# Splitting and loading first only the form of q and k that the row maxima use, in the first batch

## Chip, cores and metric

One NeuronCore of a Trainium2 chip runs the whole program. The metric is the device time of one execution in microseconds (us); smaller is better. The core has a matrix engine (TensorE, PE in the profile), a vector engine (VectorE, DVE), a scalar engine (ScalarE, ACT), GpSimd (POOL) and a queue engine (SyncE, SP) that here only issues DMAs. Each executes its own instruction list in order and waits on semaphores.

## What is computed

The input x has 8 batches of 512 rows and 128 columns, in float32. Cut to what matters:

```
x = x + layernorm(attention(layernorm(x)))
x = x + layernorm(ffn(layernorm(x)))

attention(x): q = x Wq; latent = (x Wk + x Wv) Wdown; k = latent Wup_k; v = latent Wup_v
    16 heads of 8 columns; scores = (q k^T / sqrt(128)) * exp(-0.01 |t - s|)
    out = softmax(scores) v; return out Wo
ffn(x): (silu(x Wg^T) * (x Wu^T)) Wd^T, weights of integers times 1/127, 384 hidden
```

## The kernel before

The decay exp(-0.01|t-s|) is a product of exp(-0.01t) and exp(0.01s) on one side of the diagonal and of the reverse factors on the other. So q and k each exist in two forms: q or k times either row of `grow`. The forms have numbers QA, QB, KB, KA = 0, 1, 2, 3. Each form is split into three bfloat16 parts, so that bfloat16 matmuls over 48 rows (six products of parts, eight columns of a head) give the accuracy of float32. The split (`split`, L280 to L287) is: "form" (multiply), "first" (cast to bfloat16), "rest" (subtract), "second" (cast), "third" (subtract and cast). Half 0 is q with both its forms side by side, half 1 is k, so each of these ten instructions works on 128 x 1024 elements.

The parts then go to DRAM (`qk_rows`, twelve DMAs by `parts_out`, L316) and come back in operand layout (`q_op`, `k_op`, by `group_in`, L324) in four groups g of four heads; a group is four DMAs, each with both forms.

Two kinds of work read the operands. The row maxima (`row_scores` on PE, L465, then `maximum` on DVE, L746) need form A of q and form A of k alone; a tile is one matmul to a 128 x 512 bank and one DVE pass, 16 tiles to a group. The maxima of a group are transposed (job "maxT"), split in two bfloat16 rows (`neg_max`, L766, L768) and written by four small DMAs into two spare rows of q_op (`maxima_in`, L305). The scores themselves (`scores` on PE, L431 to L440; DVE fixes the diagonal block, L735; `shift` on PE adds the last part, L451; ACT takes the exponential, L624; `weighted` multiplies by v, L476) need both forms and the maxima.

The program is a sequence of phases p = -2 to 8, each with 32 slots n. Attention of batch b runs in phase p = b, eight slots to a head group; the projections and the split of batch b in phase b - 2, its operand loads, v and first maxima in phase b - 1, the layer's rest in b + 1. Maxima run LEAD = 14 slots ahead of the scores, two tiles to a slot, so 28 tiles of batch 0 lie in slots 18 to 31 of phase -1. Small matmul jobs (PRE, NEXT, ATT, POST: a slot, a name, a number) share the bank `work`; each waits until the one before was read. Jobs of phase p = -1 before: v at 6.5, xT at 7.5, q at 9, k at 15, maxT of group 0 at 25.5.

Phases -2 and -1 and the weights' preparation are the prologue. There the split of batch 0 runs on DVE and ACT; from batch 1 on it runs on POOL. POOL also raises the variances to -1/2 (L873). x of batch b + 2 is loaded by `x_load` (L330), which waits for the transposes (xT) of the batch before. The FFN weights are dequantised on DVE, transposed on PE (`turn_weights`, L501) and copied by ACT before phase 0 begins (`turned_copied`). `warm` issues matmuls of constants, 128 x 256, whose results nobody reads (L488).

SP's list in the prologue: loads of inputs; x of batch 1; twelve spills; then (p = -1) wait for all spills, groups 0 and 1, x of batch 2, maxima of group 0, groups 2 and 3, twelve spills of batch 1; then (p = 0) wait for these, group 0 of batch 1, maxima of group 1, group 1 of batch 1, maxima of group 2, groups 2 and 3, maxima of group 3, spills of batch 2, maxima of the next batch's group 0.

Of the kernel before, what the change touches and what calls it, by code (L numbers as in the profile page):

```python
# [70 lines left out]
WARM = {"v": 6, "xT": 3, "q": 3, "k": 0}  # L71
FILL = {31: 2, 0: 2}

# [11 lines left out]
def jobs(p):  # L85

    pre, nxt, att, post = runs(p)
    return sorted(((PRE if pre else ()) + (NEXT if nxt else ()) + (ATT if att else ()) + (POST if post else ())),
                  key=lambda job: job[0])
# [28 lines left out]
def max_tiles(p, n):  # L118

    g, first = (n + LEAD) // GS, (n + LEAD) % GS * MAX_TILES  # L120
    _, nxt, att, _ = runs(p)
    if not (nxt if g >= NG else att):
        return g, ()
    return g, range(first, first + MAX_TILES)
# [8 lines left out]
def sandwich(nc, x, w_q, w_k, w_v, w_o, w_dkv, w_uk, w_uv, w_gate, w_up, w_down, out):  # L133
    with ExitStack() as ctx:
# [92 lines left out]
        part2_ready, part3_ready = sem("part2_ready"), sem("part3_ready")  # L227
        root_ready = [sem(f"root_ready_{n}") for n in ("x", "y", "x1", "f")]
# [44 lines left out]

        def split(eng, ops, j, step, half):
# [15 lines left out]
        def sync_phase(sp, p, par):  # L290
# [17 lines left out]
            def parts_out(half, part):  # L308

                wait(sp, (part1_ready, part2_ready, part3_ready)[part], 2 * j + half + 1)  # L310
                of_part = [row for row, q in enumerate((Q_PART, K_PART)[half]) if q == part]
                step = of_part[1] - of_part[0] if len(of_part) > 1 else 1
                for form in (2 * half, 2 * half + 1):
                    src = parts[:, part:part + 1, form, :].broadcast_to([P, len(of_part), S])
                    dst = spill[par, form].rearrange("(n d) (h t) -> (d h) n t", n=len(Q_PART), h=H)
                    sp.dma_start(dst[:, of_part[0]:of_part[-1] + 1:step, :], src).then_inc(spilled[half], 16)  # L316
# [20 lines left out]
            if p == -2:  # L337
                x_load(1)
                for part in range(3):
                    parts_out(0, part)  # L340
                    parts_out(1, part)
                return
            if p == -1:
                for half in range(2):
                    wait(sp, spilled[half], 16 * DMAS_OUT)
                group_in(0)
                group_in(1)
                x_load(2)
                maxima_in(4)
                group_in(2)  # L350
                group_in(3)
                for part in range(3):
                    parts_out(0, part)
                    parts_out(1, part)
                return
            if pre and p > 0:
                x_load(j)
            if load:
                wait(sp, shifted, SLOTS * p)
                for half in range(2):  # L360
                    wait(sp, spilled[half], 16 * DMAS_OUT * (p + 2))
                group_in(0)
            if att:
# [20 lines left out]
        def _(sp):  # L384
# [26 lines left out]
            for half in range(2):  # L411
                sp.wait_ge(spilled[half], 16 * DMAS_OUT * B)


        def pe_phase(pe, p, par):
# [3 lines left out]
            def scores(n):  # L419

                g, kt, pair = n // GS, n % GS // 2, n % 2
                if n % GS == 0:
# [32 lines left out]
            def row_scores(n, tile):  # L455
# [3 lines left out]
                for i in tiles[tile:tile + 1]:  # L459
                    if i == 0:  # L460
# [34 lines left out]

            def turn_weights():
# [13 lines left out]
            def job(kind, i):  # L510
# [7 lines left out]
                if kind == "xT":  # L518
                    pe.wait_ge(normed[0], 2 * (j + 1))
                    mm = turn(lambda t: xn[:, t, :])  # L520
                elif kind in "qk":
# [31 lines left out]
            if p == -2:  # L553
                warm(WARM["v"])
            if p == 0:
                pe.wait_ge(op_ones, 16 * 6)
                pe.wait_ge(turned_copied, 3)
            if att:
                scores(0)
            row_scores(0, 0)  # L560
            for n in range(SLOTS):

                fill(n - .25)
                row_scores(n, 1)
                fill(n)
# [6 lines left out]
                for kind, i in jobs_of(p, n):  # L572
                    job(kind, i)
                    if p == -2:
                        warm(WARM[kind])
# [3 lines left out]
                if p == -1 and n == 8:  # L579
# [3 lines left out]
                for kind, i in jobs_of(p, n + .5):  # L583
                    job(kind, i)
                    if p == -2:
                        warm(WARM[kind])

        @block.tensor
        def _(pe):

            pe.wait_ge(ident_ready, 1)
            pe.wait_ge(filler_set, 1)
            pe.wait_ge(sum_ready, 1)
            pe.transpose(score[:, 0, 0, 0:D], wkv[:, 0, :], ident[:]).then_inc(fold_done, 1)
            pe.wait_ge(fold_copied, 1)
            pe.matmul(score[0:DL, 0, 1, 0:D], wd_sb[:], wkv_sum_t, start=True, stop=True).then_inc(fold_done, 1)
            pe.wait_ge(fold_copied, 2)
            for i in range(2):
                mm = pe.matmul(score[:, 0, 0, D * i:D * i + D], lat_t[:], wup[:, i, :], start=True, stop=True)
            mm.then_inc(fold_done, 1)  # L600
            pe.wait_ge(fold_copied, 4)
# [3 lines left out]
        def act_phase(act, p, par):  # L605
            pre, load, att, post = runs(p)
            j, nxt = p + 2, 1 - par

            def cast(step, half):

                f = slice(2 * half, 2 * half + 2)
                if step == "first":
                    act.wait_ge(form_ready, 2 * j + half + 1)
                    wait(act, spilled[half], 16 * DMAS_OUT * j)
                    nc.scalar.copy(parts[:, 0, f, :], forms[:, f, :]).then_inc(part1_ready, 1)
                else:
                    act.wait_ge(rest1_ready, 2 * j + half + 1)
                    nc.scalar.copy(parts[:, 1, f, :], forms[:, f, :]).then_inc(part2_ready, 1)

            for n in range(SLOTS):  # L620
# [42 lines left out]
                if p == -2:  # L663
                    for slot, step, half in PARTS:
                        if slot == n and step in ("first", "second"):
                            cast(step, half)
                if p == -1 and n == 15:
# [6 lines left out]
        def _(act):  # L674
# [11 lines left out]
            ins.then_inc(fold_copied, 1)  # L686
            act.wait_ge(fold_done, 3)
# [4 lines left out]
            act_phase(act, -2, 0)  # L692
# [283 lines left out]
```

## Time and profile before

| | us |
|---|---|
| median of 3 runs | 642.32 (642.03 to 643.09) |
| the profiled execution | 642.48 |
| its span, first to last instruction | 640.3 |
| mean granted TensorE clock over the span | 0.932 of full |

Times in the trace count from the start of the span. The profiled execution is 2.2 us longer than its span. PE is busy 86% of the span, DVE 81%, ACT 55%, POOL 45%. Matmuls are pipelined and their ends are modelled, so a busy PE is not PE at its peak.

### The profile page before, as it was taken

To read this page: it belongs to the slowest core of one execution; us is meant where nothing else is said; L and a number is where in the kernel's file an instruction comes from. 1 tells how busy PE (TensorE), PEld (TensorE's weight loads), DVE (VectorE), ACT (ScalarE), POOL (GpSimd) and SP (SyncE) were. 2 spreads that over 40 slices of the span, in tenths; PEclk is the share of its full clock that TensorE was granted. 3 is DMA by queue.
4 is the path that set the end of the run, shared out by engine and by line. 5 is a ranking of instruction groups with operands and counts; after the bars stand their busy time and mean duration, and the time that the engine had idled before them with its cause. 6 is when DMAs were issued, how large, how long until landed. Compare 5 with 4: busy or idle time off the path is not lost.

```text
span 640.3 us, 11749 instructions
## 1 busy us (share of the span) xinstructions
PE 551.8 (86%) x4116; PEld 219.2 (34%) x4116; DVE 520.0 (81%) x1786; ACT 351.9 (55%) x440; POOL 286.1 (45%) x294
## 2 busy tenths in 40 slices
PE   4388798799998999999999999899988999899875
PEld 2122232243343333343344334333333334232343
DVE  3669589998899988988899989998889888884334
ACT  2411366565656665566556665567656655647611
POOL 5073137036744577445924674457632422314131
PEclk9665899998999999988999899999999999969978
DMA  3657734534153325334254414432523400100000
GB/s 97 203 109 193 204 86 135 143 71 100 52 166 100 76 60 193 90 68 100 84 164 103 101 57 160 110 72 60 191 69 69 100 2 3 34 3 19 1 16 16
DMA packets 54266, 58.94 MB, mean 92 GB/s; under 512 B 6592, under 2 KB 41472, under 8 KB 54208
## 3 DMA queue, kind: packets, MB, share of 16 engines
q1 hardware_dynamic: 53648, 56.36, 33.4%
q0 software_dynamic: 560, 1.84, 1.0%
q8 instruction: 32, 0.52, 0.3%
q14 instruction: 26, 0.21, 0.1%
HBM read 30.26 MB, written 27.26 MB: 90 GB/s over the span
## 4 chain that ended last, share of the span: by engine, by line
PE 58%; DVE 26%; issue 3%; ACT 3%; SPq 3%; DMA 1%; POOL 1%; DVEq 0%; POOLq 0%
PE o_acc L476 17%; DVE max_junk L746 15%; PE rowscore L465 11%; PE work L544 7%; PE work L548 4%; PE work L507 3%; PE score L451 3%; PE work L523 2%; DVE score L735 2%; PE score L436 2%; PE score L431 2%; PE work L538 2%; DVE hid L790 2%; SPq L316 1%; DVE stats L706 1%
## 5 line engine op out<-in xcount | busy, mean ns | idle before, releaser
L746 DVE CUSTOM_DVE_ANT_0 max_junk<-rowscore,fix_row 128x512 bf16<-128x512 f32 x512 | 335.4, 684 | 46.7 <-PE rowscore L465 43.6
L624 ACT ACTIVATE probs<-score 128x1024 f32<-128x1024 f32 x256 | 262.0, 1023 | 177.2 <-PE score L451 174.3
L465 PE MATMUL rowscore<-k_op,q_op 48*128 48x512 bf16 x512 | 161.8, 408 | 33.5 <-DVE row_max L746 32.3
L873 POOL TENSOR_TENSOR rstd<-rstd,minus_half 128x4 f32<-128x4 f32 x32 | 32.6, 1020 | 258.1 <-DVE rstd L728 258.1
L476 PE MATMUL o_acc<-probs,v_op 128*32 128x512 f32 x1024 | 143.4, 634 | 1.1 <-ACT probs L624 1.1
L735 DVE TENSOR_TENSOR score<-score,fix_key 128x256 f32<-128x256 f32 x256 | 108.9, 425 | 11.5 <-PE score L440 11.3
L465 PEld LDWEIGHTS rowscore<-k_op,q_op 48*128 48x128 bf16 x512 | 39.9, 93 | 198.3 <-DVE row_max L746 156.2
L451 PE MATMUL score<-q_op,shift_rows 50*128 50x128 bf16 x512 | 69.7, 228 | 1.6 <-DVE score L735 1.5
L440 PE MATMUL score<-q_op,k_op 48*128 48x128 bf16 x512 | 68.4, 223 | 0.0
L431 PE MATMUL score<-q_op,k_op 50*128 50x256 bf16 (+2 forms) x384 | 63.3, 278 | 3.5 <-DMA q_op<-neg_max 3.3
L436 PE MATMUL score<-q_op,k_op 50*128 50x256 bf16 (+2 forms) x384 | 62.5, 278 | 0.0
L544 PE MATMUL work<-x1n_t,wffn 128*128 128x512 f32 x84 | 47.3, 645 | 4.4 <-DVE hid L790 3.9
L900 POOL TENSOR_TENSOR th<-th,gates 128x512 f32<-128x512 f32 x21 | 26.8, 1276 | 48.6 <-ACT th L658 48.6
L280 POOL TENSOR_TENSOR forms<-qk,grow 128x1024 f32<-128x1024 f32 x14 | 33.0, 2356 | 33.5 <-ACT qk L640 26.8
L746 DVE DVE_READ_ACCUMULATOR2_ANT row_max<- 128x1 f32 x512 | 41.5, 81 | 0.0
L451 PEld LDWEIGHTS score<-q_op,shift_rows 50*128 50x128 bf16 x512 | 25.3, 94 | 43.7 <-DVE score L735 36.6
L440 PEld LDWEIGHTS score<-q_op,k_op 48*128 48x128 bf16 x512 | 30.5, 97 | 1.3 <-issue 0.2
L284 POOL TENSOR_TENSOR forms<-forms,parts 128x1024 f32<-128x1024 f32 x14 | 29.9, 2134 | 0.7
L287 POOL TENSOR_TENSOR parts<-forms,parts 128x1024 bf16<-128x1024 f32 x14 | 29.6, 2130 | 0.0
L476 PEld LDWEIGHTS o_acc<-probs,v_op 128*32 128x32 f32 x1024 | 20.4, 109 | 23.9 <-issue 19.4
L548 PE MATMUL work<-wffn,hid 128*128 128x128 f32 x168 | 26.2, 292 | 2.3 <-DVE attn L757 1.7
L902 POOL TENSOR_TENSOR th<-th,gates 128x512 f32<-128x512 f32 x21 | 26.7, 1273 | 1.6
(123 smaller groups left out, 598.9 us busy)
## 6 DMA issues: line engine op xcount, KB each, us to landing
qk_rows<-parts SPq DMA_DIRECT2D x32, 384.0 KB, 3.3
q_op<-qk_rows SPq DMA_DIRECT2D x64, 192.0 KB, 3.7
k_op<-qk_rows SPq DMA_DIRECT2D x64, 192.0 KB, 4.6
qk_rows<-parts SPq DMA_DIRECT2D x32, 256.0 KB, 3.6
qk_rows<-parts SPq DMA_DIRECT2D x32, 128.0 KB, 2.8
x_in<-L_attn_x SPq DMA_DIRECT2D x8, 256.0 KB, 2.8
q_op<-neg_max SPq DMA_DIRECT2D x128, 4.0 KB
x_res<-L_attn_x SPq DMA_DIRECT2D x8, 256.0 KB, 4.8
```

Source lines behind the costliest of these rows:

```text
L280: ops.tensor_tensor(forms[:, f, :], qk[:, half:half + 1, :].broadcast_to([P, 2, S]), grow[:], ALU.mult).then_inc(form_ready, 1)
L431: pe.matmul(score[:, n % 2, e, after], k_op[par][rows, KEY_A, h, keys], q_op[par][rows, FORM_A, h, after], start=True, stop=True, skip_gro ...
L436: pe.matmul(score[:, n % 2, e, before], k_op[par][rows, KEY_B, h, keys], q_op[par][rows, FORM_B, h, before], start=True, stop=True, skip_g ...
L440: mm = pe.matmul(score[:, n % 2, e, keys], k_op[par][rows, KEY_A, h, keys], q_op[par][rows, FORM_A, h, keys], start=True, stop=False, skip ...
L451: mm = pe.matmul(score[:, n % 2, e, keys], shift_rows[rows, :], q_op[par][rows, FORM_A, 2 * g + pair, keys], start=False, stop=True, skip_ ...
L465: pe.matmul(rowscore[:, e, :], q_op[batch][rows, FORM_A, h, P * qt:P * qt + P], k_op[batch][rows, KEY_A, h, :], start=True, stop=True).the ...
L476: mm = pe.matmul(o_acc[32 * i:32 * i + 32, :], v[:, kt, g * HG + i, :], probs[:, (n + i // 2) % 4, i % 2, :], start=kt == 0, stop=kt == T - 1)
L544: mm = pe.matmul(ffn_bank(p, kind, i), wffn[:, 0 if kind == "gate" else 1, i, :], x1n_t[:], start=True, stop=True)
L548: mm = pe.matmul(ffn_bank(p, kind, i), hid[:, k, P * i:P * i + P], wffn[:, 2, k, :], start=k == 0, stop=k == J - 1)
L624: nc.scalar.activation(probs[:, n % 4], score[:, n % 2], ACT.Exp, scale=SCORE_SCALE).then_inc(exp_done, 1)
L735: nc.vector.tensor_tensor(block_, block_, fix_key[:, None, :].broadcast_to([P, 2, P]), ALU.mult).then_inc(fixed, 1)
L746: nc.vector.tensor_tensor_reduce(out=max_junk[:, e, :], in0=rowscore[:, e, :], in1=fix_row[:, first:first + S], scale=1.0, scalar=-3.0e38, ...
```

## The change

In batch 0 the forms QA and KA (FIRST_FORM) are made, split, written and loaded first, with semaphores of their own; QB and KB (LATER_FORM) follow. All DVE, ACT and DMA instructions of that split are halved in size and doubled in number. `form_in` loads one form of a group (four DMAs of half size). In phase -1 the maxima start at slot 0 instead of 18, and the jobs stand at xT 9, q 11, k 12.5, v 10, maxT 8; the weights' dequantising and transposing move from the head of the phase and slot 8 to slot 13. x of batch 0 is normalised before the decay's rows are clamped, its transposes go before the last fold of the weights (`fold_up`); x of batch 1 is normalised within the split of the later forms. Constant matmuls are added: 12 and 2 in the weights' fold, 36 after the split's matmuls, two in each of the 14 slots with maxima (`keep_warm`), 14 ahead of the first scores. SP's list becomes: six first spills, groups 0 and 1 of the first forms, six later spills, x of batch 2, later forms of groups 0 and 1, group 2, maxima of group 0, group 3; then (p = 0) maxima of group 1, the twelve spills of batch 1, groups 0 and 1 of batch 1, maxima of group 2 and on as before. POOL clears v_op after the first normalisation rather than before.

```
-WARM = {"v": 6, "xT": 3, "q": 3, "k": 0}
+WARM = {"sum": 12, "down": 2, "xT": 4, "up": 2, "q": 2, "k": 4, "split": 36, "tile": 2, "score": 14}
+PRE_0 = ((9, "xT", 0), (11, "q", 0), (12.5, "k", 0))
+NEXT_0 = ((10, "v", 0), (8, "maxT", 4))
+TILES_0 = 0
+WEIGHTS_0 = 13
 def max_tiles(p, n):
+    if p == -1:
+        ahead = n - TILES_0
+        return NG + max(ahead, 0) // GS, range(ahead % GS * MAX_TILES, ahead % GS * MAX_TILES + MAX_TILES) if 0 <= ahead < LEAD else ()
 sync_phase:
+            def form_in(g, ahead):
+                for half, op in enumerate((q_op[nxt], k_op[nxt])):
+                    f = (FIRST_FORM if ahead else LATER_FORM)[half]
+                    for e in range(2):
+                        first = (PAIRS * e + 2 * g) * S
+                        sp.dma_start(op[side(e, ROWS), f % 2, 2 * g:2 * g + 2, :].rearrange("p h t -> p (h t)"),
+                                     spill[nxt, f, :, first:first + 2 * S]).then_inc(first_in[g] if ahead else operands_in[g], 16)
             if p == -2:
                 x_load(1)
-                for part in range(3):
-                    parts_out(0, part)
-                    parts_out(1, part)
+                for half, part in ((0, 0), (0, 1), (0, 2), (1, 0), (1, 1), (1, 2)):
+                    first_out(half, part)
                 return
             if p == -1:
+                sp.wait_ge(first_spilled, 16 * DMAS_OUT)
+                form_in(0, True)
+                form_in(1, True)
+                for half, part in ((0, 0), (0, 1), (0, 2), (1, 0), (1, 1), (1, 2)):
+                    later_out(half, part)
+                x_load(2)
                 for half in range(2):
-                    wait(sp, spilled[half], 16 * DMAS_OUT)
-                group_in(0)
-                group_in(1)
-                x_load(2)
+                    sp.wait_ge(spilled[half], spilled_by(0))
+                form_in(0, False)
+                form_in(1, False)
+                group_in(2)
                 maxima_in(4)
-                group_in(2)
                 group_in(3)
-                for part in range(3):
-                    parts_out(0, part)
-                    parts_out(1, part)
                 return
+            if p == 0:
+                maxima_in(1)
+                for half in range(2):
+                    for part in range(3):
+                        parts_out(half, part, 1)
             if load:
...
-            if att:
+            if att and p > 0:
                 maxima_in(1)
 pe_phase:
             if p == -2:
-                warm(WARM["v"])
+                for _, kind, i in jobs(p):
+                    warm(WARM[kind])
+                    job(kind, i)
+                    if kind == "xT":
+                        warm(WARM["up"])
+                        fold_up()
+                warm(WARM["split"])
+                return
             if p == 0:
                 pe.wait_ge(op_ones, 16 * 6)
                 pe.wait_ge(turned_copied, 3)
+                for _ in range(WARM["score"]):
+                    pe.matmul(score[:, 0, 0, 0:2 * P], filler[:, 0:P], filler[:, 0:2 * P], start=True, stop=True)
...
+                if p == -1 and n < LEAD:
+                    keep_warm(n)
 dve_phase:
+            if p == -2:
+                dve.wait_ge(x_loaded, 16)
+                norm_sums(x_in, 0)
+                norm_moments(0, 0)
+                dve.wait_ge(kv_loaded, 16 * 6)
+                nc.vector.tensor_tensor(wkv[:, 0, :], wkv[:, 0, :], wkv[:, 1, :], ALU.add).then_inc(sum_ready, 1)
+                norm_apply(x_in, xn, 0, 0)
...
+                order = ("form", 0), ("rest", 0), ("form", 1), ("third", 0), ("rest", 1), ("third", 1)
+                for step, half in order:
+                    first_split(dve, nc.vector, step, half, True)
+                first_split(dve, nc.vector, "form", 0, False)
+                first_split(dve, nc.vector, "form", 1, False)
+                dve.wait_ge(x_loaded, 16 * 2)
+                norm_sums(x_in, 0)
+                norm_moments(0, 1)
+                first_split(dve, nc.vector, "rest", 0, False)
+                first_split(dve, nc.vector, "rest", 1, False)
+                norm_apply(x_in, xn, 0, 1)
+                first_split(dve, nc.vector, "third", 0, False)
+                first_split(dve, nc.vector, "third", 1, False)
+                return
```

## Rows read from the trace of the kernel before

**Rows 1.** The page: the span; a load's size (issue count, KB each, us to landing).

```profile
span 640.3 us, 11749 instructions
...
q_op<-qk_rows SPq DMA_DIRECT2D x64, 192.0 KB, 3.7
```

**Rows 2.** Timeline of ACT: start us, us, what, count, idle before and releaser.

```profile
17.57 1.05 ACT L615 CAST parts<-forms 128x1024 bf16<-128x1024 f32 x1 [1.29 <-DVE forms L280]
...
58.53 1.02 ACT L624 ACTIVATE probs<-score 128x1024 f32<-128x1024 f32 x1 [19.87 <-PE score L451]
...
74.15 1.03 ACT L624 ACTIVATE probs<-score 128x1024 f32<-128x1024 f32 x1
...
80.04 1.02 ACT L624 ACTIVATE probs<-score 128x1024 f32<-128x1024 f32 x1
...
96.12 1.03 ACT L624 ACTIVATE probs<-score 128x1024 f32<-128x1024 f32 x1
```

**Rows 3.** Timeline of DVE in the prologue.

```profile
5.52 0.29 DVE L858 TENSOR_TENSOR hid<-hid 128x128 f32<-128x128 f32 x1 [4.14 <-DMA attn<-L_attn_W_q]
...
7.83 0.86 DVE L706 BATCH_NORM_STATS2 stats<-x_in 128x6 f32<-128x128 f32 x4
...
16.31 1.23 DVE L280 TENSOR_TENSOR forms<-qk,grow 128x1024 f32<-128x1024 f32 x1 [4.57 <-ACT qk L640]
...
37.25 0.69 DVE L746 CUSTOM_DVE_ANT_0 max_junk<-rowscore,fix_row 128x512 bf16<-128x512 f32 x1 [6.98 <-PE rowscore L465]
...
37.86 0.69 DVE L746 CUSTOM_DVE_ANT_0 max_junk<-rowscore,fix_row 128x512 bf16<-128x512 f32 x1
```

**Rows 4.** Timeline of PE, prologue and the scores' start in slot 8.

```profile
9.55 1.46 PE L488 MATMUL rowscore<-filler 128*128 128x256 bf16 x6 [0.59 <-ACT wkv_full L691]
...
13.58 2.07 PE L523 MATMUL work<-xn_t,wq_sb 128*128 128x512 f32 x2
...
30.41 1.09 PE L507 MATMUL work<-ident,x_in 128*128 128x128 f32 x4 [10.10 <-DVE x_in L714]
31.29 1.49 PE L501 MATMUL score<-ident,hid 128*128 128x128 f32 x6
...
35.77 1.12 PE L523 MATMUL work<-xn_t,wkv_full 128*128 128x512 f32 x2 [0.68 <-ACT qk L640]
...
42.81 1.22 PE L465 MATMUL rowscore<-k_op,q_op 48*128 48x512 bf16 x2 [0.18 <-DVE row_max L746]
...
56.48 0.47 PE L431 MATMUL score<-q_op,k_op 50*128 50x384 bf16 x1
...
77.29 0.50 PE L431 MATMUL score<-q_op,k_op 50*128 50x384 bf16 x2 [3.28 <-DMA q_op<-neg_max]
```

**Rows 5.** Timeline of SP: the issuing of DMAs (start, us of issuing, count).

```profile
18.64 10.16 SPq L316 DMA_DIRECT2D qk_rows<-parts  x12
30.47 0.80 SPq L324 DMA_DIRECT2D q_op<-qk_rows  x2
...
55.24 10.12 SPq L316 DMA_DIRECT2D qk_rows<-parts  x12
70.38 0.79 SPq L324 DMA_DIRECT2D q_op<-qk_rows  x2
...
72.16 2.16 SPq L305 DMA_DIRECT2D q_op<-neg_max  x4
```

**Rows 6.** Windows: stretch, PE, PEld, DVE, ACT, POOL busy, granted clock, DMA share, GB/s.

```profile
35.00:38.00 3.00, 1.54 (x5) 0.40 (x4) 0.75 (x3) 1.66 (x4) 2.16 (x1) 1.00 1.08 208
38.00:65.00 27.00, 23.15 (x70) 5.35 (x72) 24.38 (x82) 3.73 (x5) 16.66 (x13) 0.51 0.57 145
75.00:82.00 7.00, 4.71 (x24) 1.68 (x24) 2.16 (x6) 1.79 (x3) 0.00 (x0) 0.56 0.54 120
```

**Rows 7.** Timeline of POOL: first and last of batch 1's ten split instructions.

```profile
35.84 2.35 POOL L280 TENSOR_TENSOR forms<-qk,grow 128x1024 f32<-128x1024 f32 x1 [6.73 <-issue]
...
49.04 4.21 POOL L287 TENSOR_TENSOR parts<-forms,parts 128x1024 bf16<-128x1024 f32 x2
```

More of the change, by code:

```diff
@@ L360, in sync_phase @@
                 for half in range(2):
-                    wait(sp, spilled[half], 16 * DMAS_OUT * (p + 2))
+                    sp.wait_ge(spilled[half], spilled_by(p + 1))
                 group_in(0)
-            if att:
+            if att and p > 0:
                 maxima_in(1)
@@ L494, in fill, with keep_warm, fold_up @@
                     keep_busy(FILL[n], work[:])
+            def keep_warm(n):
+                for _ in range(WARM["tile"]):
+                    pe.matmul(score[:, 0, 0, 0:2 * P], filler[:, 0:P], filler[:, 0:2 * P], start=True, stop=True)
+            def fold_up():
+                pe.wait_ge(fold_copied, 3)
+                for i in range(2):
+                    mm = pe.matmul(score[:, 0, 0, D * i:D * i + D], lat_t[:], wup[:, i, :], start=True, stop=True)
+                mm.then_inc(fold_done, 1)
             def turn_weights():
@@ L520, in job @@
                     mm = turn(lambda t: xn[:, t, :])
+                elif p == -2 and kind == "k":
+                    pe.wait_ge(fold_copied, 4)
+                    mm = pe.matmul(work[:], wkv_full[:, 0, :], xn_t[0][:], start=True, stop=True)
                 elif kind in "qk":
@@ L557, in pe_phase @@
                 pe.wait_ge(turned_copied, 3)
+                for _ in range(WARM["score"]):
+                    pe.matmul(score[:, 0, 0, 0:2 * P], filler[:, 0:P], filler[:, 0:2 * P], start=True, stop=True)
             if att:
@@ L592, in _ @@
             pe.wait_ge(filler_set, 1)
+            for _ in range(WARM["sum"]):
+                pe.matmul(rowscore[:, 0, 0:2 * P], filler[:, 0:P], filler[:, 0:2 * P], start=True, stop=True)
             pe.wait_ge(sum_ready, 1)
             pe.transpose(score[:, 0, 0, 0:D], wkv[:, 0, :], ident[:]).then_inc(fold_done, 1)
+            for _ in range(WARM["down"]):
+                pe.matmul(rowscore[:, 0, 0:2 * P], filler[:, 0:P], filler[:, 0:2 * P], start=True, stop=True)
             pe.wait_ge(fold_copied, 1)
@@ L597, in _ @@
             pe.wait_ge(fold_copied, 2)
[L598 to L601, printed above, removed]
             over_phases(pe_phase)(pe)
@@ L607, in act_phase @@
             j, nxt = p + 2, 1 - par
[L609 to L618, printed above, removed]
             for n in range(SLOTS):
@@ L662, in act_phase @@
                         nc.scalar.copy(yn[:, i, :], ffn_bank(p, kind, i)).then_inc(job_read, 1)
[L663 to L667, printed above, removed]
+                if p == -1 and n == WEIGHTS_0:
                     for m in range(3):
@@ L825, in dve_phase @@
                     fix(n)
-                events(n)
-                if p == -2:
-                    for slot, step, half in PARTS:
-                        if slot == n and step in ("form", "rest", "third"):
-                            split(dve, nc.vector, j, step, half)
-                    if p == -1 and n == 19:
-                        dve.wait_ge(fix_ready, 1)
+                if p == -1 and n == WEIGHTS_0:
+                    dve.wait_ge(w_loaded, 16 * 4)
+                    for m in range(3):
+                        nc.vector.tensor_scalar(w_raw[:, m, :].rearrange("p (j d) -> p j d", j=J), w_int[m], DEQUANT,
+                                                0.5 if m == 2 else 1.0, ALU.mult, ALU.mult).then_inc(dequantised, 1)
+                events(n)
                 maximum(n, 0)
@@ L836, in dve_phase @@
                 events(n + .5)
-                if pre and not att and n == X_APPLY:
-                    norm_apply(x_in, xn, 0, j)
                 if ends(p) and n == Y_APPLY:
```

108 lines of the change are left out of this document (79 added, 29 removed).

## The prediction

> **What bounds the kernel now.** I began with the span and the busy shares, but they average over stages. All edits lie in the prologue and in the order of SP's list up to phase 0; from phase 1 on the program is the same. So the question is by how much phase 0 ends earlier, and I read the timelines of each engine up to 100 us. ACT's is the quickest to read: its exponentials are the beat of the attention phases. The first comes at 58.53, after a wait of 19.87 for the scores [rows 2]; nothing of the 640.3 us [rows 1] before it is attention. Backwards from there: the first scores are issued at 56.48 [rows 4], right after 28 tiles of maxima that DVE begins at 37.25 [rows 3], which cost 1.40 us per two tiles (two matmuls of 1.22 and 0.18 idle, [rows 4]). The maxima wait for the operands of group 0, whose loads are issued from 30.47, behind twelve spills that take SP from 18.64 to 28.80 [rows 5]; a k job of batch 1 ends on PE at 36.89 [rows 4], about when the operands land, so there two things end together.
>
> The second thing the timeline shows is a hole. Exponentials 7 and 8 of phase 0 stand at 74.15 and 80.04 [rows 2]. PE waited 3.28 us, until 77.29, for the small DMAs that bring the maxima of group 1 [rows 4]. SP issued them from 72.16. In its list they stand behind twelve spills of batch 1 (issued from 55.24), the wait for their landing, and group 0 of batch 1, from 70.38 [rows 5]. The windows show the third thing: the granted clock is 0.51, so 1.2 GHz nearly throughout, from 38 to 65 us, and again 0.56 in 75 to 82 [rows 6], the stretch of the hole.
>
> **The change, step by step. To q.** PE's fold of the weights hangs on the sum at 5.52 [rows 3] and stays. x's statistics (0.86) stood at 7.83 behind the clamps [rows 3]; now they precede 5.52. The transposes can then follow the fold's second copy, which I put 2.2 after the sum, at 7.7, and four fillers; a filler is 0.24 (1.46 for six, [rows 4]), so they start near 8.7. They take 1.1 (1.09, [rows 4]). Then, ahead of q, come four fillers (1.0) and the last fold matmuls (about 1.2). q starts near 12.0, against 13.58 [rows 4], and with its 2.07 ends at 14.1: 1.6 us gained. The 12 fillers at the start fall in the wait for the weights and cost nothing; were the sum there at once they would cost 2.9.
>
> **The first split.** An instruction of 128 x 1024 takes 1.23 on DVE and 1.05 on ACT [rows 2, 3]. Half of it is not in this part of the trace; it lies between half (0.62, 0.53) and the whole, and I take 0.69 and 0.59. With q copied at 14.7, k's matmul (four fillers, 1.1 to 2.0) and copy end near 16.7; then form, cast, rest, cast and third of k follow hand to hand, with q's third among them: the last part is ready at about 20.1. Six spills cost half the issue time of twelve and are nearly all issued by then, so the last is issued at 20.3. Before, the last issue to the wait's end was some 2.0 us (28.4 to 30.47, [rows 5]). So the first forms are in DRAM at 22.4 instead of 30.4.
>
> **The first load.** In phase 0 four loads of 192 KB and the small ones behind them took 6.9 us, from 70.38 to 77.29 [rows 1, 4, 5]. Loads run at 208 GB/s [rows 6], so 786 kB are 3.8 us and 3.1 is fixed. Half the bytes: 22.4 + 3.1 + 1.9 = 27.4, and the first tile on DVE at 27.7. That is 9.5 us earlier than 37.25. DVE's own list ends before it: eight more half instructions and the second normalisation after 20.1 end near 26.5. That is what hides them; if the loads were 1 us quicker, DVE would set the start.
>
> **Twenty-eight tiles.** Fourteen slots of 1.40 and about 0.8 for the maxT in between were 20.4 us at the low clock. At the high one tiles start 0.61 apart (37.25, 37.86, [rows 3]), 1.22 instead of 1.40 for two, so 14 slots could take 2.5 less. The two fillers of each slot may lift the clock, but they also add 0.5 us of PE at the low clock, which leaves no slack there: bounds 1.22 and 1.50 a slot. I take 19.1 for the whole. Then xT, v, q, k of batch 1 now stand between tiles, where before they preceded them. Each holds PE for 1.1 (1.09, 1.12, [rows 4]) against a slack of 0.4 in a slot, so it costs 0.7; three do, k hides behind the dequantising that DVE now does in slot 13 (0.9). Together 3.0, bounds 0 and 6. The last tile ends near 49.8. The nine weight transposes (1.49 for six, [rows 4], so 2.3) overlap the last two tiles; with ACT's copy the weights are ready near 51. Fourteen fillers more: 1.5 at 2.4 GHz, 3.4 at 1.2. PE is at the first scores at 52.5 to 54.4.
>
> **SP's new list** ends at about the same time, by another road. x of batch 2 waits for batch 1's transposes, which moved into slot 9: 27.7 + 9 x 1.36 + 0.6 for the maxT, then 1.5 of matmuls, makes 41.6. Behind this wait stand the later forms of groups 0 and 1, group 2 and the maxima of group 0. The issuing is 0.4 + 5.3 + 2.2 (thirteen loads at 0.43, four small at 0.54, from [rows 5]), to 49.5, but the bytes (x 262 kB, then 1573 kB) need 3.1 + 8.8: the maxima land near 53.5. A load of x with shorter rows could be slower, and the fixed 3.1 may be 2.5. I put the first scores at 53.0, 3.5 us before 56.48, bounds 50.5 and 57. So of the 9.5 us won at the first tile six are given back, three to jobs and fillers, three to maxima that no longer end the wait.
>
> **Phase 0.** The maxima of group 1 now precede the spills. DVE has them in slot 3, about 8.5 us after the first scores, SP is free by then, four issues (2.16, [rows 5]) and a landing of 3.1 make 67, and the scores want them in slot 8, at about 70: the hole of 3.3 us goes. With it goes most of the low clock of 75 to 82 and of the first slots: a matmul job of 1.12 at the high clock takes 2.07 at the low [rows 4], and I put both together at 1.5 (0 to 2.5).
>
> Sum: 3.5 + 3.3 + 1.5 = 8.3. From the profiled execution's 642.48 that gives 634.2; against the median of the runs, 642.32, it is 634.0, which I take.
>
> The Trainium skill, in "TensorE: Matmul & The Clock Gate", section "What's actually happening", says that the array's default is the throttled state and that activity releases it. The clock of 38 to 65 us [rows 6] agrees only in part: PE counts as busy for 23.15 of 27 us and stays at 0.51. By the rule the fillers would lift the whole stretch of tiles, and the tiles alone would come 1.2 us below my 19.1.
>
> **What could go later.** POOL's split of batch 1 starts with q's copy, now near 46.5, and takes 17.4 (35.84 to 53.25, [rows 7]), so it ends near 64. Twelve spills and their landing took 15.1 (55.24 to 70.38) with two groups' loads in front of them; now they start at about 63 with nothing in front and end at about 76. Groups 0 and 1 of batch 1 follow, and the maxima of group 2 behind both: 76 + 3.1 + 7.6 = 86.7. Scores of slot 16 want them about 2 us before exponential 16, which was at 96.12 [rows 2] and would be at 87.9, so at 86. That is a wait of 0.7, within the error of the sum; I leave it out and keep up to 3 for the range.
>
> **Rivals.** (1) *The clock stays at 1.2 GHz in the tiles and jobs.* For it: [rows 6], 0.51 at a PE busy 86%. Tiles cost 1.4 or more a slot, jobs of 2.07 instead of 1.12, fillers 3.4: the first scores at 57. Only the hole and a little clock remain, 4: 638.5. Chance 0.17. (2) *Tiles and jobs overlap better, clock high.* For it: 0.61 a tile, and a slack of 0.4 that may be larger. First scores at 50.5, gain 6 + 3.3 + 1.7 = 11: 631.3. Against: SP's bytes, which must then also be quicker. Chance 0.18. By the Trainium skill's rule on the clock gate, named above, this is how the tiles should go. (3) *The hole moves to slot 16.* The maxima of group 2 land 4 us later than summed, because the spills still take 15 and the loads queue: gain 4.5, 637.8. Chance 0.06. (4) *Slower.* The same queue as in (3): the maxima of group 2 behind twelve spills and two groups' loads. It decides from 9 us of lateness (landing at 95 or later); 12 us give 645. It would need the spills to last 25 us, against 15.1 in [rows 5]. Chance 0.04. The forecast itself has 0.55, with its own range 632.0 to 636.5.
>
> The range reaches over (1) to (3): 629.8 to 638.8. Differences below 0.2% (1.3 us) can't be told from none here. Slower 0.04, same 0.03, faster 0.93.
>
> **What would show it.** First tile on DVE at 27 to 28.5 (before 37.25); first spill of batch 0 on SP at about 16; x of batch 2 issued at 41 to 43 after a long wait of SP for PE's transposes; first scores at 52 to 54, released by the maxima's DMA or right behind fillers; exponential 8 about 18 us after the first one, against 21.5; no wait for the maxima of group 1; exponential 16 near 88, and from there every beat 8 us early up to the end. The prediction is wrong if tiles take over 23 us in all, if the clock row between 35 and 50 is 0.5, or if slot 16 waits over 1 us for a DMA.

## The result, and the profile after

| | median us | ratio to before, 95% interval |
|---|---|---|
| before | 642.32 (7 runs, 640.66 to 643.72) | |
| changed | 637.95 (7 runs, 634.73 to 639.66) | 0.9936 (0.9912 to 0.9960) |

By the ratio it is faster by 4.1 us (by the medians 4.4) where 8.3 were forecast. Runs over 1.5% above the fastest of their kernel are left out of every ratio here, which matters for e4 below, where four of twelve go. The profiled execution of the changed kernel is the quickest of its seven, 634.73, so its span says little; its beats are compared instead. First the page and ACT's timeline, the exponentials that answer to [rows 1, 2]:

```profile
span 632.9 us, 11945 instructions
```

```profile
56.80 1.02 ACT L715 ACTIVATE probs<-score 128x1024 f32<-128x1024 f32 x1 [4.57 <-PE score L529]
...
75.62 1.06 ACT L715 ACTIVATE probs<-score 128x1024 f32<-128x1024 f32 x1
...
91.53 1.03 ACT L715 ACTIVATE probs<-score 128x1024 f32<-128x1024 f32 x1
```

Exponentials 0, 8 and 16 of phase 0 come 1.73, 4.42 and 4.59 us earlier than in [rows 2]. What the profiled run gained beyond that came later in the span, where the two programs are the same. But beats vary too. A second profile of the same kernel (e15 below, 639.81 us) has:

```profile
57.88 1.02 ACT L715 ACTIVATE probs<-score 128x1024 f32<-128x1024 f32 x1 [4.67 <-PE score L529]
...
79.74 1.02 ACT L715 ACTIVATE probs<-score 128x1024 f32<-128x1024 f32 x1
...
96.67 1.03 ACT L715 ACTIVATE probs<-score 128x1024 f32<-128x1024 f32 x1
```

That is 0.65 and 0.30 us earlier than before, and then 0.55 later. PE waits for no DMA in phase 0 in either profile; the granted clock differs, 0.77 from 64.27 to 75.62 in the first and 0.50 from 65.20 to 79.74 in the second. So it is partly luck that the 4.59 of the first lies near the gain in the medians.

DVE's timeline, which answers to [rows 3]:

```profile
7.36 0.62 DVE L925 TENSOR_SCALAR fix_row<-fix_row 128x896 f32<-128x896 f32 x1
...
24.47 0.69 DVE L846 CUSTOM_DVE_ANT_0 max_junk<-rowscore,fix_row 128x512 bf16<-128x512 f32 x1 [1.52 <-PE rowscore L545]
...
27.56 0.69 DVE L846 CUSTOM_DVE_ANT_0 max_junk<-rowscore,fix_row 128x512 bf16<-128x512 f32 x1 [0.38 <-PE rowscore L545]
...
30.65 0.69 DVE L846 CUSTOM_DVE_ANT_0 max_junk<-rowscore,fix_row 128x512 bf16<-128x512 f32 x1 [0.38 <-PE rowscore L545]
...
46.07 1.73 DVE L950 TENSOR_SCALAR hid<-x 128x384 f32<-128x384 int32 x1
47.72 1.19 DVE L950 TENSOR_SCALAR hid<-x_res 128x384 f32<-128x384 int32 x1
48.83 2.29 DVE L950 TENSOR_SCALAR hid<-yn 128x384 f32<-128x384 int32 x1
51.04 0.68 DVE L846 CUSTOM_DVE_ANT_0 max_junk<-rowscore,fix_row 128x512 bf16<-128x512 f32 x1
51.65 0.68 DVE L846 CUSTOM_DVE_ANT_0 max_junk<-rowscore,fix_row 128x512 bf16<-128x512 f32 x1
...
61.27 1.52 DVE L827 TENSOR_SCALAR neg_mean<-moments 128x4 f32<-128x4 f32 x1
```

The first tile is 12.8 us earlier than at 37.25. But the 28 tiles last until 52.33, 27.9 us. Four tiles take 3.09 (27.56 to 30.65), where [rows 4] give 2.80. And the three dequantising instructions take 5.0, from 46.07 to 51.04. In the kernel before they took 0.35 each, while POOL stood idle until 28.10; the first of them there:

```profile
25.60 0.35 DVE L821 TENSOR_SCALAR hid<-x 128x384 f32<-128x384 int32 x1
```

In the changed kernel, POOL's timeline beside them is:

```profile
45.24 2.35 POOL L327 TENSOR_TENSOR forms<-qk,grow 128x1024 f32<-128x1024 f32 x1 [24.63 <-ACT qk L731]
47.66 1.04 POOL L1004 CAST parts<-forms 128x1024 bf16<-128x1024 f32 x1
48.78 2.13 POOL L331 TENSOR_TENSOR forms<-forms,parts 128x1024 f32<-128x1024 f32 x1
...
58.55 4.21 POOL L334 TENSOR_TENSOR parts<-forms,parts 128x1024 bf16<-128x1024 f32 x2
```

Set the ends side by side. POOL's instructions end at 47.59, 48.70 and 50.91; DVE's end at 47.80, 48.91 and 51.12, each 0.21 later. Such an instruction does not run slowly: it stands until GpSimd's current one is over, does its 0.35, and when the next one of DVE comes, GpSimd's next is already in. Below this is called the lock. `neg_mean`, four columns, takes 1.52 instead of about 0.17 in the same way and ends at 62.79, as POOL's pair ends at 62.76. The tiles next to them, which read one operand from PSUM, take their 0.69 whatever GpSimd does.

PE and SP, which answer to [rows 4, 5]:

```profile
9.29 1.02 PE L618 MATMUL work<-xn_t,wq_sb 128*128 128x512 f32 x2
...
23.72 0.61 PE L545 MATMUL rowscore<-k_op,q_op 48*128 48x512 bf16 x2 [7.67 <-DMA k_op<-qk_rows]
...
52.38 3.08 PE L661 MATMUL score<-filler 128*128 128x256 bf16 x14 [0.66 <-ACT wffn L758]
55.39 0.50 PE L509 MATMUL score<-q_op,k_op 50*128 50x384 bf16 x2
```

```profile
19.81 0.80 SPq L385 DMA_DIRECT2D q_op<-qk_rows  x2
...
40.22 0.37 SPq L400 DMA_DIRECT2D x_in<-L_attn_x  x1
...
46.33 2.21 SPq L352 DMA_DIRECT2D q_op<-neg_max  x4
...
66.19 8.81 SPq L361 DMA_DIRECT2D qk_rows<-parts  x12
77.32 0.80 SPq L394 DMA_DIRECT2D q_op<-qk_rows  x2
...
81.00 2.13 SPq L352 DMA_DIRECT2D q_op<-neg_max  x4
```

Windows of PE alone: stretch, its length and PE's busy time, granted clock, DMA share, GB/s:

```profile
24.00:40.00 16.00, 15.62 (x45) 0.50 0.33 109
40.00:56.00 16.00, 12.46 (x58) 0.82 0.68 165
```

The first scores come right behind the fillers, not behind a DMA: the maxima of group 0 had landed.

### The profile page after: what moved, and what is told of

Its sections match the earlier page's. It is cut to its first block, busy times and chain, and to the rows that moved or that the text cites. A ratio compares the mean times of both kernels' runs of the same rounds, so it can differ in the third digit from the quotient of the medians.

```text
span 632.9 us, 11945 instructions
## 1 busy us (share of the span) xinstructions
PE 554.7 (88%) x4199; PEld 224.2 (35%) x4208; DVE 524.1 (83%) x1792; ACT 352.8 (56%) x444; POOL 286.7 (45%) x294
## 4 chain that ended last, share of the span: by engine, by line
PE 62%; DVE 28%; ACT 3%; issue 3%; DMA 1%; POOL 1%; SPq 1%; DVEq 0%; POOLq 0%
PE o_acc L556 18%; DVE max_junk L846 15%; PE rowscore L545 12%; PE work L639 7%; PE work L643 4%; PE work L599 3%; PE score L529 3%; DVE score L835 2%; PE work L618 2%; PE score L514 2%; PE score L509 2%; PE work L633 2%; DVE hid L890 2%; DVE stats L806 1%; PE score L518 1%
## 5 line engine op out<-in xcount | busy, mean ns | idle before, releaser
L715 ACT ACTIVATE probs<-score 128x1024 f32<-128x1024 f32 x256 | 262.0, 1024 | 164.7 <-PE score L529 161.8
L545 PE MATMUL rowscore<-k_op,q_op 48*128 48x512 bf16 x512 | 157.2, 407 | 38.4 <-DVE row_max L846 29.3
```

The source lines that it names most:

```text
L545: pe.matmul(rowscore[:, e, :], q_op[batch][rows, FORM_A, h, P * qt:P * qt + P], k_op[batch][rows, KEY_A, h, :], start=True, stop=True).the ...
L715: nc.scalar.activation(probs[:, n % 4], score[:, n % 2], ACT.Exp, scale=SCORE_SCALE).then_inc(exp_done, 1)
```

## The experiments

Each was timed in turns with the kernel before; a ratio is to that kernel. Line numbers in their rows are their own.

**GpSimd against VectorE: e1 and e2.** e1:

```
             if p == -1:
                 dve.wait_ge(fix_ready, 1)
+                dve.wait_ge(w_loaded, 16 * 4)
+                for m in range(3):
+                    nc.vector.tensor_scalar(w_raw[:, m, :].rearrange("p (j d) -> p j d", j=J), w_int[m], DEQUANT,
...
-                if p == -1 and n == WEIGHTS_0:
-                    dve.wait_ge(w_loaded, 16 * 4)
-                    for m in range(3):
...
```

> The changed kernel with the three dequantising instructions moved from slot 13 to the head of phase -1, ahead of the first maximum. In the changed kernel they take 1.73, 1.19 and 2.29 us in slot 13, while GpSimd multiplies; in the kernel before 0.35 each, GpSimd idle. Theory A (a VectorE instruction of this kind is held up by GpSimd's): they take 0.35 again, in the 1.5 us in which VectorE waits for the first tile anyway, and the weights are ready 4 to 5 us earlier, so first scores near 51.3 instead of 55.4 and 4 us off the time (to a ratio of 0.987 against the kernel before). Rival B (the maxima's small DMAs behind the operand loads land near 53, so the weights hide them only just): first scores near 53, 2 us off. Rival C (the conversion from integers is slow whenever it comes late): the instructions still take over 1 us each and nothing is won.

e2:

```
                         if slot == n:
+                            if p == -1 and (step, half) == ("form", 0):
+                                pool.wait_ge(dequantised, 3)
```

> The changed kernel with one wait more: GpSimd begins batch 1's split only when the dequantising of slot 13 is done. The instructions of VectorE stay where they are. Theory A (held up by GpSimd): 0.35 us each, first scores 4 us earlier than 55.4; GpSimd's split begins near 47 instead of 45.2 and ends 2 us later, which may cost 0 to 1.5 in phase 0. Rival C (slow by itself in that place, by type or by the loads running then): still 5 us for the three, and the time is the changed kernel's or slower.

Measured: e1 0.9871 (0.9835 to 0.9908), e2 0.9887 (0.9848 to 0.9926). DVE in e1, then DVE and POOL in e2:

```profile
24.20 0.35 DVE L946 TENSOR_SCALAR hid<-x 128x384 f32<-128x384 int32 x1
...
24.74 0.35 DVE L946 TENSOR_SCALAR hid<-yn 128x384 f32<-128x384 int32 x1
```

```profile
48.76 0.35 DVE L950 TENSOR_SCALAR hid<-x 128x384 f32<-128x384 int32 x1
49.03 0.35 DVE L950 TENSOR_SCALAR hid<-x_res 128x384 f32<-128x384 int32 x1
49.30 0.35 DVE L950 TENSOR_SCALAR hid<-yn 128x384 f32<-128x384 int32 x1
```

```profile
49.79 2.35 POOL L327 TENSOR_TENSOR forms<-qk,grow 128x1024 f32<-128x1024 f32 x1 [25.68 <-DVE hid L950]
```

In e2 the instructions stand where they stood, with loads running and at the same slot; only GpSimd is kept away, and 5.0 us become 0.8. Theory A holds and C falls. In e1 the first scores are at 51.88, so B does not hold there either, though its mechanism comes back in e10. The ratio of e1 is 0.0065 below that of the changed kernel, 4.2 us, and that of e2 3.1 us: this is what GpSimd's hold on three instructions cost.

**The fillers: e3, e4, e12.** e3 sets "tile": 0, e4 sets "score": 0, each alone in the changed kernel. e12 adds to the kernel of e5 (below) two such matmuls in each of the 14 slots with maxima.

> The changed kernel without the two constant matmuls in each slot with maxima. In the changed kernel a slot of two tiles takes 1.545 us at 1.2 GHz (0.38 idle every second slot), against 1.40 before, and the clock rises only at 42 us. Theory D (the fillers cost and do not lift the clock while tiles are all there is): 1.40 a slot, 1.2 to 2 us less until the first job, but the clock may stay low in the jobs and give 1 to 2 back: a time 0 to 1.5 us lower. Rival E (the fillers carry the clock of what follows): jobs and phase 0 lose 3 us or more and it is slower than the changed kernel by 1 to 3.

> The changed kernel without the fourteen constant matmuls ahead of the first scores, which take 3.08 us there (at 1.2 GHz in part). Theory D: first scores 3 us earlier, at 52.4, of which the lower clock of the next slots takes back 0 to 2, so 1 to 3 us lower. Rival B: the maxima's DMAs land near 53 to 55, the fillers only fill that wait, and less than 1 us is won. Rival E: the slots after them run at 1.2 GHz and lose as much as was won.

> The kernel before with the new place of batch 1's spills (as e5_order_alone, ratio 0.991) and two fillers in each slot of maxima of phase -1. Fillers cost 0.145 us in each of 14 slots at 1.2 GHz, 2.0 us; if they do not lift the clock in that stretch (in the changed kernel 16 tiles ran at 1.2 GHz with them) the ratio is 0.993 to 0.995. Rival: the clock is high when the scores begin, phase 0 starts without its slow slots, and the ratio is 0.988 or below.

Measured: e3 0.9943 (0.9912 to 0.9974), e4 0.9886 (0.9850 to 0.9923), e12 0.9983 (0.9950 to 1.0016). e3 can't be told from the changed kernel. e4 can't either: its intervals overlap with it, and the ratio's middle, 3 us lower, rests on the eight quickest of twelve runs, while the median of all twelve, 636.95, is 1.0 us below the changed kernel's. In e12 fillers cost more than the 2.0 us of their own, about 4 to 5: the ratio was 0.991 and 0.992 without them (e5, e16). Part of that is a wait that its profile shows in slot 16:

```profile
92.85 0.50 PE L433 MATMUL score<-q_op,k_op 50*128 50x384 bf16 x2 [2.54 <-DMA q_op<-neg_max]
```

**One half of the change at a time: e5 and e6.** e5, on the kernel before:

```
                 group_in(3)
-                for part in range(3):
-                    parts_out(0, part)
-                    parts_out(1, part)
                 return
...
+            if p == 0:
+                maxima_in(1)
+                for half in range(2):
+                    for part in range(3):
+                        parts_out(half, part, 1, 1)
...
                 group_in(0)
-            if att:
+            if att and p > 0:
                 maxima_in(1)
```

e6 undoes this order in the changed kernel: the twelve spills stand behind group 3 in phase -1 again, and the maxima of group 1 behind group 0 of batch 1.

> The kernel before with one part of the change alone: batch 1's twelve spills leave phase -1 and stand, as in the changed kernel, behind the maxima of group 1 at the head of phase 0. The wait of 3.28 us of slot 8 in phase 0 goes, and with it part of the low clock after it: 3.3 to 4.8 us off, ratio 0.9925 to 0.995. Rival: the maxima of group 2, behind the spills' landing and two groups' loads, come late for slot 16 (first scores at 56.5, spills from 67, landed at 79, these maxima at 89 where slot 16 would want them at 90): if so 1 to 3 of it are lost again.

> The changed kernel with only this undone: batch 1's spills stand before the maxima of group 1 again, and these behind group 0 of batch 1. GpSimd ends its split at 62.8 in the changed kernel, so the spills land only near 71, the maxima near 79, and the scores of slot 8, wanted at 74, wait 4 to 5 us: the whole gain is gone, ratio 0.999 to 1.003. Rival: the hole is filled by other work and costs under 2 us, ratio near 0.996. Together with the run that has the order alone this shows whether the early first form is worth anything without the new order.

Measured: e5 0.9908 (0.9875 to 0.9942), e6 1.0001 (0.9979 to 1.0022). So a dozen DMAs moved behind four small ones give at least what the whole change gives, and the rest of the change, the early form, by itself gives nothing that can be told from noise. In e6 the hole is there again. The profile puts its end down to the loads of group 0, but what these scores need are the maxima of group 1, which stand right behind those loads in SP's list (issued from 72.47):

```profile
77.41 0.51 PE L507 MATMUL score<-q_op,k_op 50*128 50x384 bf16 x2 [2.81 <-DMA q_op<-qk_rows]
```

The changed kernel and the order alone were run again, unchanged, on one chip.

> The changed kernel once more, beside e16. Ratio 0.992 to 0.995.

> The kernel before with the new place of the spills alone, once more, for a comparison with the changed kernel on one chip. Theory: the first form's part of the change (earlier tiles, fillers, dequantising beside GpSimd) is worth nothing as built: equal to or below e15, ratio 0.990 to 0.995. Rival: the low clock of its profiled run is the usual case and it is slower than e15 by 2 us or more.

Measured: the changed kernel 0.9961 (0.9930 to 0.9993), median 639.43 of 12; the order alone 0.9919 (0.9892 to 0.9946), median 635.02 of 12. By the medians the early form as built takes 4.4 us from what the order gives, by the ratios 2.7; the two intervals just overlap. ACT's timeline of e16:

```profile
59.73 1.02 ACT L626 ACTIVATE probs<-score 128x1024 f32<-128x1024 f32 x1 [20.08 <-PE score L453]
...
76.73 1.05 ACT L626 ACTIVATE probs<-score 128x1024 f32<-128x1024 f32 x1
```

Its exponential 8 comes 17.0 us after the first, against 21.5 in [rows 2]: 4.5 us, the hole and the clock after it. The profile of e5, the same kernel, shows how much of that is the clock. It has no wait for a DMA in phase 0 either, yet its exponential 8 comes 21.7 us after the first (58.74 and 80.42): the granted clock was 0.50 from 65.87 to 80.42, where e16 had 0.99 from 66.86 to 76.73. That run took 642.02, the slowest of its six; the profiled run of e16 took 635.78.

**Mending it: e7, e9, e10, e11, e13, e14.** e7, in the changed kernel:

```
-PRE_0 = ((9, "xT", 0), (11, "q", 0), (12.5, "k", 0))
-NEXT_0 = ((10, "v", 0), (8, "maxT", 4))
-TILES_0 = 0
-WEIGHTS_0 = 13
+PRE_0 = ((0, "xT", 0), (3, "q", 0), (5, "k", 0))
+NEXT_0 = ((7, "v", 0), (9, "maxT", 4))
+TILES_0 = 1
+WEIGHTS_0 = 14
```

e9 is e7 with e1's edit and both kinds of fillers left out. e10 is e1 and e4, e11 is e1, e3 and e4.

> The changed kernel with batch 1's jobs ahead of or early among the tiles: transposes in slot 0, before the first tile (tiles from slot 1), q in slot 3, k in 5, v in 7, the maxima's transpose in 9, the weights in 14. PE stands idle from 16 to 23.7 in the changed kernel, so the transposes are free there, and x of batch 2 no longer holds SP until 40. GpSimd's split starts near 29 instead of 45 and ends near 47, about when the dequantising starts. Theory A: the three instructions then cost 0.35 to 1 us each, 3 to 4 us less than 5.2; and the transposes save 1: first scores near 51, 4 to 5 us off the changed kernel, ratio 0.986 to 0.988. Rival: GpSimd's instructions hold up other VectorE work or the jobs cost the same at low clock, and less than 2 us are won.

> The order of e7_jobs_ahead with the dequantising at the head of the phase and without the fillers in the tiles' slots and ahead of the first scores. If the parts add up: first scores near 46 to 48 (last tile near 45), 8 to 9 us before the changed kernel, of which the low clock after them takes back up to 2; ratio 0.980 to 0.984. Rival: SP's maxima, behind the operand loads, now end the wait for the first scores; they are no longer held by x of batch 2, so this should not bind before 42. Rival: without fillers the clock stays at 1.2 GHz through the tiles and into phase 0 and costs 2 to 4 us more.

> The dequantising at the head of phase -1 (as in e1_dequant_first, ratio 0.987) and also without the fourteen fillers, which take 1.69 us there, ahead of the first scores. If fillers only cost: first scores at 50.2 instead of 51.9, ratio 0.984 to 0.986. Rival: the maxima's DMAs, issued from 46 to 48 behind the loads of the later forms, land no earlier than about 51 and first scores come near 51.5: nothing won, 0.987. Rival: the slots after them run at 1.2 GHz and give it back.

> As e10_dequant_first_no_score_fillers and without the two fillers of each slot of tiles: 1.40 instead of 1.545 us a slot at the low clock, about 1 us less up to the first job, but jobs at the low clock (q took 2.07 there against 1.12) and 2.3 to 3 us more in the weights' transposes and the slots after. Sum near zero: ratio 0.983 to 0.988, and the same as e10 within 0.002. If fillers carry the clock, it is slower than e10 by 2 us or more.

Measured: e7 0.9883 (0.9852 to 0.9915), e9 0.9889 (0.9860 to 0.9919), e10 0.9857 (0.9809 to 0.9905), e11 0.9903 (0.9861 to 0.9946). e7 shows the lock once more, DVE and then POOL:

```profile
49.72 0.97 DVE L950 TENSOR_SCALAR hid<-x 128x384 f32<-128x384 int32 x1
50.61 0.35 DVE L950 TENSOR_SCALAR hid<-x_res 128x384 f32<-128x384 int32 x1
```

```profile
46.27 4.20 POOL L334 TENSOR_TENSOR parts<-forms,parts 128x1024 bf16<-128x1024 f32 x2
```

POOL's last instruction ends at 50.47, the first dequantising at 50.69, and the next takes 0.35. But q and k in the tiles' slots, at 1.2 GHz, make DVE wait 1.80 and 2.08 us there, and e7 stayed at the upper edge of its forecast.

e10 met the rival that its expectation names. Its PE has:

```profile
53.03 0.34 PE L509 MATMUL score<-q_op,k_op 50*128 50x384 bf16 x2 [2.17 <-DMA q_op<-neg_max]
```

e11 has the same wait, 2.34 us, until 53.05. Once the dequantising and the fillers are out of the way, the maxima of group 0, issued from 48.23 in e10, are what the first scores wait for. The ratios of e1, e10 and e11 can't be told apart.

e9 missed altogether, 0.989 for 0.980 to 0.984. Its PE has:

```profile
87.04 0.34 PE L509 MATMUL score<-q_op,k_op 50*128 50x384 bf16 x2 [3.46 <-DMA q_op<-neg_max]
```

and its SP:

```profile
62.68 9.18 SPq L361 DMA_DIRECT2D qk_rows<-parts  x12
74.98 0.80 SPq L394 DMA_DIRECT2D q_op<-qk_rows  x2
...
78.97 2.13 SPq L352 DMA_DIRECT2D q_op<-neg_max  x4
```

That is the third rival of the prediction: spills in phase 0, two groups' loads behind their landing, and the maxima of group 2 behind both. They land at 87, though the scores start at 52.11. In the changed kernel itself they were just in time (issued from 81.00, and no wait). With jobs ahead GpSimd is done by 50, so the spills can be out before the maxima of group 1 exist:

```
                 group_in(3)
+                for half in range(2):
+                    for part in range(3):
+                        parts_out(half, part)
                 return
...
             if p == 0:
                 maxima_in(1)
-                for half in range(2):
-                    for part in range(3):
-                        parts_out(half, part, 1)
```

e13 is e7 with this, e1's and e4's edits; e14 is e13 without the tiles' fillers.

> Jobs ahead and dequantising first, fillers in the tiles' slots but none ahead of the scores, and batch 1's twelve spills put back behind group 3 of batch 0, ahead of the maxima of group 1. GpSimd ends its split near 50 there, so SP, idle from 47 to 60, can issue them by 57 and they land near 60, before the maxima of group 1 are ready. If the wait for the maxima of group 2 in slot 16 (3.46 us in e9_all_together) came from the spills' place, both holes are gone: ratio 0.980 to 0.985 and no DMA among PE's waits in phase 0. Rival: the spills now delay the small DMAs of group 0 or 1 by 2 us or more: 0.987 or worse.

> As e13_spills_between without the two fillers of each slot of tiles. If the slower ratio of e11 against e10 (0.990, 0.986) was the hole in slot 16 and not the clock, there is no difference now (within 0.002 of e13). If fillers carry the clock in jobs and first slots it is slower than e13 by 2 us or more.

Measured: e13 0.9798 (0.9752 to 0.9844), median 626.93; e14 0.9819 (0.9774 to 0.9864). PE waits for no DMA in phase 0 in either, and SP of e13 has room on both sides:

```profile
45.77 9.39 SPq L361 DMA_DIRECT2D qk_rows<-parts  x12
59.42 2.12 SPq L352 DMA_DIRECT2D q_op<-neg_max  x4
...
74.76 2.13 SPq L352 DMA_DIRECT2D q_op<-neg_max  x4
```

e14 is e9 with nothing but the spills' place changed: the wait of 3.46 us is gone, and the ratio falls from 0.989 to 0.982 (on two chips, each against the kernel before). e13 beats both kernels: 2.0% below the kernel before, where the change gave 0.4 to 0.6%. With its own order of the queue the early form pays, for the order alone on the old prologue gives 0.8 to 0.9%. Whether the tiles' fillers help is not settled (e14 and e13 differ by less than their intervals).

## Why the prediction was wrong

The direction and the outer range (629.8 to 638.8) were right; the size, 8.3 us, was twice the measured 4.1. By steps:

- *To q, first split, first load.* First tile forecast at 27.7, measured at 24.47. PE ran at 2.4 GHz there: q took 1.02, not 2.07, and started at 9.29, not 12.0. I had taken the twelve fillers at the start as costing nothing, and giving nothing either. They stood ahead of this clock; that they brought it was not tested by itself.
- *Twenty-eight tiles: the step that failed.* Forecast 22.1 us, measured 27.9. Of the 5.8 more, 4.1 are the dequantising (5.0 for 0.9), the mis-sized term. I took its duration from a place where GpSimd was idle and moved it to a place where GpSimd had just begun its split, which I had myself put at 46.5 (measured 45.24). Another 1.5 is the pace of the first 16 tiles, 1.545 a slot for the 1.36 in my sum to slot 9: PE was busy 15.62 of 16 us with the fillers in, and the clock stayed at 0.50. The jobs cost little more than was forecast (0.99, 1.05 and 0.57 for three, 2.6 for 2.1). Over 23 us for all tiles was a sign of being wrong that I had named, and it came.
- *SP's list* was forecast to end at 53.5 and decide. (My sum for the load of x was off: 27.7 + 12.2 + 0.6 + 1.5 is 42.0, not 41.6; it came at 40.22.) It did not decide: the fillers did, at 1.2 GHz in part, 3.08 us. First scores at 55.39 for 53.0: the term of 3.5 us measured 1.1 (1.7 at the exponentials; 0.65 in e15). It was close behind all the same: in e10 the maxima land 4.80 us after the start of their issue, which puts them near 51.1 in the changed kernel, an estimate.
- *Phase 0.* The wait of 3.28 us went as said. What came on top was the clock, and that term, 1.5 with a lower bound of 0, is open. Exponential 8 came 21.51 us after the first before; without the wait 18.2 are left. Measured were 18.82 in the changed kernel, 21.86 in e15, the same kernel, at a clock of 0.50 from 65.20 on, and 17.16 in e3 at 1.00 from 64.27 to 74.13. So 0.6 and 3.6 us were lost and 1.1 gained, by runs that differ little or not at all in program. `neg_mean`, held up by GpSimd for 1.35 us (its split now ends 9 us later, in the middle of phase 0), shows no such cost: in e3, whose beats are the quickest of these, it was held up too, 1.00 for 0.17.
- *What could go later.* The forecast of the maxima of group 2 "within the error" held for this kernel and turned out to be the next bound: e3, e9, e11 and e12 wait for them 1.8 to 3.5 us.

The miss is thus carried by one term. With the dequantising moved away, e1 measures 0.9871, 8.3 us below the kernel before, the forecast to the digit; that is luck in part, since the first tile was 3.2 us earlier than said and the pace of the tiles and the clock of phase 0 erred the other way. Rival 1, the slow clock, named a time near the measured one, 638.5 for 637.95, but by another road: of the 28 tiles only the first 16 ran at the low clock, q took 1.12 us and not 2.07, and the first scores came at 55.39, not 57. And of the 3.5 us for the earlier head none is shown as built: e6, which has it without the new order, is at 1.0001.

The rivals named a slow clock and a queue, none named GpSimd. The Trainium skill, "SBUF — State Buffer", section "Who interferes with whom", says that a VectorE `tensor_scalar` in a mode that uses two ports and any GpSimd instruction exclude each other for a whole instruction, while a VectorE instruction with one SBUF input outside these modes does not meet GpSimd. The traces agree on both: three ends 0.21 us behind GpSimd's, and tiles at 0.67 to 0.69 all along; which mode an instruction ran in no trace here shows. The clamp of `fix_row` shows it in the prologue too: 0.62 us now (7.36), and this in the kernel before, DVE and POOL, where it ran beside the clearing of v_op:

```profile
5.73 2.05 DVE L860 TENSOR_SCALAR fix_row<-fix_row 128x896 f32<-128x896 f32 x1
```

```profile
3.54 1.80 POOL L949 MEMSET v_op<- 128x2048 f32 x1
...
5.48 1.82 POOL L949 MEMSET v_op<- 128x2048 f32 x1
7.36 0.56 POOL L951 MEMSET v_op<- 128x64 f32 x1
```

The second of the large ones ends at 7.30 and the clamp at 7.78. The lock works the other way too: the small memset behind them, 0.20 at 5.39, takes 0.56 here and ends at 7.92, 0.14 behind the clamp. The row was in the trace that I read: an instruction of 128 x 896 that takes 2.05 where one of 128 x 1024 takes 1.23 was the hint.

## What to carry to other kernels

When an instruction moves, price it by what its new neighbours on the other engines do, not by its old row; a VectorE `tensor_scalar` from SBUF to SBUF put next to GpSimd's long instructions costs their remaining time, here up to 1.9 us each. Before you make the head of a chain quicker, try the change of queue order alone: here it gave at least as much as the whole rebuild. And when parts do not add up, look for the next transfer in the queue: a small DMA behind large ones was a bound here that no faster engine moved. Take a second profile of the same kernel before you read a few microseconds off its beats.

## What the runs showed of the hardware

- A VectorE instruction stalled by GpSimd shows the stall as its own duration, not as idle time: 1.73, 1.19 and 2.29 us for 0.35. It ends behind GpSimd's current instruction by its own free duration less 0.14: 0.21 for the 0.35 of the dequantising, 0.03 for the 0.17 of `neg_mean`, 0.48 for the 0.62 of the clamp.
- With PE busy 15.62 of 16 us (tiles of 48 rows and fillers of 128) the granted clock stayed at 0.50; in the next 16 us it was 0.82 (0.71 in e15), so 2.4 GHz for the greater part, with transposes and float32 jobs mixed in. Twelve fillers alone at the very start were followed by float32 matmuls at the higher clock from 9.29 on.
- Runs of one kernel differ by some 1% here (625 to 632 for e13, 633 to 642 for e5), and the beats of two profiles of one kernel differ as well: exponential 16 at 91.53 and 96.67 in the changed kernel, at 97.35 and 92.64 in the order alone (e5, e16). The granted clock of phase 0 goes with it, 0.50 from 65.87 to 80.42 in e5 and 0.99 from 66.86 to 76.73 in e16. What sets the clock apart in two runs of one program was not tested.
